# An identity matrix from VectorE and one product, and the later spans' column work moved out of the first span

### What is the reference?

```python
# first layer
in_fts = inlayer2 @ W1.T
f1, f2 = in_fts @ w2 + b2, in_fts @ w3 + b3
logits = adj * (f1[:, None] + f2[None, :])
coefs = softmax(leaky_relu(logits, 0.01) + bias_mat, axis=1)   # bias_mat: -1e9 where adj is 0
x = layernorm(x + coefs @ x)
# second: x = layernorm(x + relu((inv_deg * A') @ x @ W.T + b)), A' = alpha*adj + (1-alpha)*I
# third:  x = layernorm(x + sum over k of coeff[k] * T_k(adj) x @ theta[k]), five orders
# fourth: x = layernorm(x + adj @ x)
```

### What does the change do?

- The identity is no longer made by GpSimd's `affine_select`. VectorE writes the numbers 0 to 127 along the row by doubling, one product with a single column of ones turns a row of them into a column, and VectorE compares the two.
- f rows of pieces 2 to 7 are written to the SBUF region `h`, on all partitions, instead of two rotating rows; the exponentials of these pieces read them there instead of the PSUM bank, so they can come later.
- The subtractions `u_low` of pieces 4 to 7, the extremes (`limits_steps`), the norms of theta (`norm_steps`, `theta_norms`) and their scales leave the first span; pieces 2 and 3 move from tiles 6 and 8 to tiles 23 and 25.
- Squaring and weighing theta moves from GpSimd to ScalarE.
- The first two adjacency loads wait for the first part of in2 instead of the second, the next two for the second part instead of x; the `add_x` transfers are spread further apart.
- The first four tiles' `y_low` come after the weights of tiles 0 and 1 instead of before tile 0.

```diff
@@ gpsimd
             nc.gpsimd.memset(ones[:, :], 1.0).then_inc(ones_ready, 1)
-            nc.gpsimd.memset(ident[:, :], 0.0).then_inc(const_ready, 1)
-            pool.wait_ge(const_ready, 1)
-            nc.gpsimd.affine_select(out=ident[:, :], in_=ident[:, :], compare_op=ALU.not_equal, fill=1.0,
-                                    base=0, pattern=[[-1, P]], channel_multiplier=1).then_inc(const_ready, 1)
...
-            pool.wait_ge(in2_in[1], 16)
+            pool.wait_ge(in2_in[0], 16)
             load_adj(0)
             load_adj(1)
-            pool.wait_ge(x_in[0], 16)
+            pool.wait_ge(in2_in[1], 16)
             load_adj(2)
             load_adj(3)
-            for k in range(1, SPANS):
-                add_x(k - 1)
-                load_adj(2 + 2 * k)
-                load_adj(3 + 2 * k)
-            add_x(SPANS - 1)
...
+            pool.wait_ge(x_in[0], 16)
+            add_x(0)
+            for load in range(4, 8):
+                load_adj(load)
+            add_x(1)
+            load_adj(8)
+            load_adj(9)
+            add_x(2)
             pool.wait_ge(f_row_done, QUADS)
             for load in range(10, LOADS):
                 if load == 14:
-                    theta_squares()
                     pool.wait_ge(y_ready, T)
                 load_adj(load)
+                if load == 11:
+                    add_x(SPANS - 1)
@@ scalar
             def f_row(q):
                 act.wait_ge(f_row_done, q + 1)
+                if q < 2:
+                    nc.scalar.activation(f_row_pair(q), f_row_bank(q)[0:2, :], ACT.Identity, bias=b32_col[0:2, :])\
+                        .then_inc(f_row_ready, 1)
+                else:
+                    nc.scalar.activation(h[:, q * WIDE:(q + 1) * WIDE], f_row_bank(q)[:, :], ACT.Identity,
+                                         bias=b32_col).then_inc(f_row_ready, 1)
...
             f_row(5)
+            e_and_r(3)
+            f_row(6)
+            f_row(7)
+            y_high(3)
+            e_and_r(4)
+            y_high(4)
             u_exp(2)
             u_exp(3)
-            e_and_r(3)
-            y_high(3)
-            f_row(6)
-            f_row(7)
-            e_and_r(4)
-            y_high(4)
+            theta_squares()
             u_exp(4)
             u_exp(5)
-            u_exp(6)
-            u_exp(7)
-            for c in range(1, SPANS):
-                fix_u(c)
+            fix_u(1)
@@ vector
+            step(nc.vector.memset(ident[:, 0:1], 0.0))
+            known = 1
+            while known < P:
+                more = ts(ident[:, known:2 * known], ident[:, 0:known], float(known), None, ALU.add)
+                known *= 2
+                if known < P:
+                    step(more)
+            more.then_inc(index_ready, 1)
+            dve.wait_ge(index_turned, 1)
+            step(nc.vector.tensor_copy(small[:, 0:1], f_turn_bank[:, 0:1]))
+            ts(ident[:, :], ident[:, :], small[:, 0:1], None, ALU.is_equal).then_inc(ident_ready, 1)
...
-            for t in range(QUAD):
-                y_low(t)
-
-            SUM_X_AT = 25
-            U_AT = {6: 2, 8: 3, 14: 4, 15: 5, 18: 6, 20: 7}
+            SUM_X_AT = 27
+            U_AT = {23: 2, 25: 3, T + 2: 4, T + 4: 5, 2 * T + 2: 6, 2 * T + 4: 7}
...
-                    if n == 22:
+                    if n == T + 6:
                         limits_steps()
-                    if n == 24:
+                    if n == T + 10:
                         norm_steps()
...
-                    if n == T + 1:
+                    if n == T + 30:
                         part_scale_steps()
@@ tensor
+            pe.wait_ge(index_ready, 1)
+            mm(f_turn_bank[:, 0:1], ident[0:1, :], ones[0:1, 0:1], start=True, stop=True).then_inc(index_turned, 1)
...
-                    if c == 0 and j == 13:
+                    if c == 1 and j == UNROLL - 1:
                         theta_norms()
```

More of the change, by code:

```diff
@@ L189, in gnn_kernel @@
         ones_ready = sem("ones_ready")
-        pool_step = sem("pool_step")
+        theta_weighed = sem("theta_weighed")
+        index_ready = sem("index_ready")
+        index_turned = sem("index_turned")
+        ident_ready = sem("ident_ready")
         bias_ready = sem("bias_ready")
@@ L296, in gnn_kernel, with f_row_pair @@
         f_turn_bank = bank[7]
+        def f_row_pair(q):
+            return f_rows[q][0:2, :] if q < 2 else h[0:2, q * WIDE:(q + 1) * WIDE]
         EARLY = QUADS - SPAN_TILES // QUAD
@@ L490, in f_row, with u_exp @@
                 act.wait_ge(f_row_done, q + 1)
-                if q >= 2:
[L492 to L499, removed]
-                    act.wait_ge(u_low_ready, q - 1)
-                nc.scalar.activation(u_full[q % 2], f_row_bank(q)[:, :], ACT.Exp, bias=U_BIAS, scale=1.0 - SLOPE)
-                nc.scalar.activation(u_halves[:, q * WIDE:(q + 1) * WIDE, 1], f_row_bank(q)[:, :], ACT.Exp,
-                                     bias=U_BIAS_CUT, scale=1.0 - SLOPE).then_inc(u_high_ready, 1)
+                if q < 2:
[4 more added lines that the diff above has]
+                                         bias=b32_col).then_inc(f_row_ready, 1)
+            def u_exp(q):
+                act.wait_ge(f_row_ready, q + 1)
+                if q >= 2:
+                    act.wait_ge(f_turned, q + 1)
+                    act.wait_ge(u_low_ready, q - 1)
+                piece = slice(q * WIDE, (q + 1) * WIDE)
+                source = f_row_bank(q)[:, :] if q < 2 else h[:, piece]
+                full, cut = (U_BIAS, U_BIAS_CUT) if q < 2 else (R_BIAS, R_BIAS_CUT)
+                nc.scalar.activation(u_full[q % 2], source, ACT.Exp, bias=full, scale=1.0 - SLOPE)
+                nc.scalar.activation(u_halves[:, piece, 1], source, ACT.Exp, bias=cut, scale=1.0 - SLOPE)\
+                    .then_inc(u_high_ready, 1)
             def e_and_r(g):
@@ L530, in fix_u, with theta_squares @@
                 nc.scalar.copy(u_words[0:1, chunk], u_words[32:33, chunk]).then_inc(u_fixed, 1)
+            def theta_squares():
+                act.wait_ge(weights_in[3], 16)
+                act.wait_ge(weights_in[4], 16)
+                nc.scalar.activation(squares[:, 0:D], wt_sb[:, :], ACT.Square).then_inc(squares_ready, 1)
+                for k in range(ORDERS):
+                    last = nc.scalar.mul(th[:, k * D:(k + 1) * D], th[:, k * D:(k + 1) * D], COEFF[k])
+                last.then_inc(theta_weighed, 1)
+                act.wait_ge(theta_weighed, 1)
+                nc.scalar.activation(squares[:, D:], th[:, :], ACT.Square).then_inc(squares_ready, 1)
             f_row(0)
@@ L571, in att_root @@
                 nc.scalar.activation(std[:, :], mv3[:, :, 1], ACT.Sqrt, bias=eps_col[:, :]).then_inc(std_ready, 1)
-            act.wait_ge(part_scale_var, 1)
-            nc.scalar.activation(small[:, 4:6], small[:, 2:4], ACT.Sqrt).then_inc(part_scale_root, 1)
             for c in range(SPANS - 1):
@@ L582, in _ @@
                         .then_inc(att_scaled, 1)
+                if c == 0:
+                    u_exp(6)
+                    u_exp(7)
+                    fix_u(2)
+                elif c == 1:
+                    fix_u(3)
                 act.wait_ge(residual_in, 16 * (c + 1))
@@ L593, in _ @@
                 last.then_inc(att_squared, 1)
+                if c == 0:
+                    act.wait_ge(part_scale_var, 1)
+                    nc.scalar.activation(small[:, 4:6], small[:, 2:4], ACT.Sqrt).then_inc(part_scale_root, 1)
                 act.wait_ge(att_squared, c + 1)
@@ L754, in norm_steps @@
                 nc.vector.reduce_max(small[:, 6:7], bank[7][:, D:WIDE], AX.X)
-                step(nc.vector.reduce_max(small[:, 7:8], bank[3][:, 0:2 * D], AX.X))
+                step(nc.vector.reduce_max(small[:, 7:8], bank[6][:, 0:2 * D], AX.X))
                 step(tt(small[:, 1:2], small[:, 6:7], small[:, 7:8], ALU.max))
@@ L845, in _ @@
             r_low(0)
-            for t in range(QUAD):
-                y_low(t)
-            SUM_X_AT = 25
-            U_AT = {6: 2, 8: 3, 14: 4, 15: 5, 18: 6, 20: 7}
+            SUM_X_AT = 27
+            U_AT = {23: 2, 25: 3, T + 2: 4, T + 4: 5, 2 * T + 2: 6, 2 * T + 4: 7}
             COLS_AT = {0: 2, 1: 3, 3: 4, 5: 5, 8: 6, 10: 7}
             R_AT = {1: 1, 4: 2, 8: 3, 12: 4}
-            Y_AT = {1: 4, 2: 6, 4: 8, 5: 10, 6: 12, 7: 14, 9: 16, 10: 18, 11: 20, 12: 22, 13: 24, 14: 26, 15: 28, 16: 30}
+            Y_AT = {0: 0, 1: 2, 2: 4, 3: 6, 4: 8, 5: 10, 6: 12, 7: 14, 9: 16, 10: 18, 11: 20, 12: 22, 13: 24, 14: 26, 15: 28, 16: 30}
             JOIN_AT, SHIFT_AT = 5, {1: 28, 2: 28, 3: 24}
@@ L875, in _ @@
                         alone_low()
-                    if n == T + 1:
+                    if n == T + 30:
                         part_scale_steps()
-                    if n == 2 * T:
+                    if n == 2 * T + 8:
                         flag_steps()
@@ L1179, in turn_f @@
                 for t in range(QUAD):
```

(17 more changed lines are left out.)

### Where does the old version spend its time?

How to read it: one execution, slowest core, us unless ns; L and a number is a source line. 1 busy time by engine, 2 the same in 40 slices (tenths; PEclk the granted TensorE clock), 3 DMA queues, 4 the chain that set the end, 5 groups by cost and what they waited for, 6 DMA issues and landing times.

```text
span 964.4 us, 21831 instructions
## 1 busy us (share of the span) xinstructions
PE 935.3 (97%) x9818; PEld 847.4 (88%) x9818; DVE 432.4 (45%) x996; ACT 147.3 (15%) x409; POOL 57.9 (6%) x95
## 2 busy tenths in 40 slices
PE   8979999997999999999999999999999999999997
PEld 4868999996888888999999999999999999988886
DVE  2989999992546465111122212212223353343233
ACT  4623222243411111000000000000000010000000
POOL 2261422100000000000000000000000000000000
PEclk9989999997999999999999999999999999999999
DMA  9999999930000000000000000000000000000000
GB/s 305 149 117 106 104 106 116 114 50 3 1 1 1 1 2 1 1 1 1 1 1 1 1 2 1 1 1 1 1 1 1 2 1 1 1 12 13 22 23 23
DMA packets 24753, 31.21 MB, mean 32 GB/s; under 512 B 1504, under 2 KB 22496, under 8 KB 24160
## 3 DMA queue, kind: packets, MB, share of 16 engines
q0 software_dynamic: 18416, 20.45, 20.4%
q1 hardware_dynamic: 5968, 9.44, 2.7%
q10 hardware_dynamic: 288, 0.13, 0.1%
HBM read 78.25 MB, written 2.10 MB: 83 GB/s over the span
## 4 chain that ended last, share of the span: by engine, by line
PE 91%; DMA 3%; issue 3%; DVE 2%; POOL 2%; ACT 0%; DVEq 0%; POOLq 0%
PE bank L1382 58%; PE bank L1328 12%; PE bank L1216 5%; PE bank L1214 5%; PE bank L1217 5%; PE bank L1392 3%; DMA work<-x_nodes 3%; DVE work L698 1%; PE bank L1291 1%; PE bank L1305 1%; PE bank L1322 1%; POOL adj L415 1%; POOL th L450 0%; PE bank L1260 0%; PE bank L1200 0%
## 5 line engine op out<-in xcount | busy, mean ns | idle before, releaser
L1382 PE MATMUL bank<-work,adj 128*128 128x256 f16 x5120 | 580.5, 273 | 0.0
L1382 PEld LDWEIGHTS bank<-work,adj 128*128 128x128 fp8e4 x5120 | 501.2, 98 | 56.8 <-DVE work L1072 0.3
L1125 DVE SCALAR_TENSOR_TENSOR h<-bank,scales,h 128x256 f32<-128x256 f32 x64 | 31.0, 484 | 340.3 <-ACT h L666 340.3
L1214 PE MATMUL bank<-xh,work 128*128 (+1 forms) x1024 | 175.7, 220 | 3.8 <-DVE work L698 3.8
L1216 PE MATMUL bank<-xh,work 128*128 (+1 forms) x1024 | 175.6, 220 | 0.0
L1217 PE MATMUL bank<-xh,work 128*128 (+1 forms) x1024 | 175.5, 220 | 0.0
L698 DVE SCALAR_TENSOR_TENSOR work<-h,r_words,adj 128x1024 f32<-128x1024 f32 x128 | 163.7, 1293 | 14.7 <-PE bank L1217 6.5
L1328 PE MATMUL bank<-work,adj 128*128 128x257 f16 x1024 | 118.3, 274 | 0.6 <-DVE work L989 0.6
L1328 PEld LDWEIGHTS bank<-work,adj 128*128 128x128 fp8e4 x1024 | 100.3, 98 | 15.2 <-DVE work L989 0.9
L1214 PEld LDWEIGHTS bank<-xh,work 128*128 128x128 f16 x1024 | 100.5, 98 | 6.2 <-issue 5.9
L1216 PEld LDWEIGHTS bank<-xh,work 128*128 128x128 f16 x1024 | 100.5, 98 | 0.9 <-issue 0.9
(11 more groups left out here) (159 smaller groups left out, 433.6 us busy)
## 6 DMA issues: line engine op xcount, KB each, us to landing
adj<-adj_blocks POOLq DMA_DIRECT2D x64, 256.0 KB, 18.4
adj<-in_t SPq DMA_DIRECT2D x4, 1024.0 KB, 8.7
adj<-x_nodes SPq DMA_DIRECT2D x4, 512.0 KB, 12.8
work<-x_nodes POOLq DMA_DIRECT2D x4, 512.0 KB, 7.5
out<-h SPq DMA_DIRECT2D x7, 256.0 KB, 2.3
tmp<-x_nodes POOLq DMA_DIRECT2D x3, 512.0 KB, 11.4
tmp<-x_nodes SPq DMA_DIRECT2D x1, 512.0 KB, 3.4
th<-theta SPq DMA_DIRECT2D x1, 320.0 KB, 19.9
```

The costliest lines, as they stand in the source:

```text
L1125: last = stt(new_b3[:, 2 * pair:2 * pair + 2, :], sums(n)[pair][:, :, 0, :], scale, low_sums(n, pair), ALU.mult, ALU.add)
L1214: mm(att_acc(c, t), top, y_top, start=(first and t % PER_BANK == 0), stop=False, skip_group_check=True)
L1382: last = mm(sums(n)[u // 2][:, u % 2, :, :].rearrange("p q d -> p (q d)"), adj3[:, j, t * P:(t + 1) * P], src[:, j, :, :].rearrange("p q d ...
```

### How fast was the old version?

| | before |
|---|---|
| median of 3 runs | 965.62 us |
| the profiled execution | 966.22 us |
| its span | 964.4 us |
| PE busy | 935.3 us, 97% |
| VectorE (DVE) busy | 432.4 us, 45% |
| ScalarE (ACT) busy | 147.3 us, 15% |
| GpSimd (POOL) busy | 57.9 us, 6% |
| chain: line 1382 (adjacency times parts, later layers) | 58% |
| chain: lines 1214, 1216, 1217 (products of the first layer) | 5% each |
| chain: transfer of x into `work` (`add_x`) | 3% |

### What happened to the run time?

| | before | after |
|---|---|---|
| median | 965.80 us (4 runs, 965.28 to 967.17) | 956.62 us (4 runs, 955.89 to 957.05) |
| profiled execution, its span | 966.22, 964.4 us | 957.05, 955.3 us |
| first span ends at | 88.2 us | 77.7 us |
| second span takes | 44.4 us | 45.8 us |
| third and fourth take | 44.4 us each | 44.4 us each |

What follows compares the result with a forecast made beforehand. The adjacency load queue was taken to set the first span's end: load 15 at 69.7 us plus weights, products and overlap, given as 74.8 us, 13.4 us earlier; less 1.5 us, gain about 12: 953.7 us, range 948.5 to 960.5 us.

Steps and rivals of the forecast that it cites:

- this wait of 7.0 us: First span: TensorE stands 7.0 us for theta's squares from GpSimd; the change takes this out, about 7 us.
- three things that hold the first span back: First span: GpSimd's late start, TensorE's wait for theta's squares, VectorE's extra work; about 5, 7 and 5 us, not simply additive.
- VectorE's relief: First span: VectorE, nearly without gaps, carries u pieces, extremes and norms; taking them out is about 5 us.
- The early start: Kernel start: GpSimd sits at affine_select until 10.81 us, first weights start at 21.23 us; removing this is about 5 us.
- the load queue: First span: adjacency loads, full all the time at 2.56 us a load; starting earlier moves later landings little.
- the landing of load 15: First span's end: tiles 30 and 31 need load 15, landed at 69.7 us; the span then ends at 74.8 us.
- 2 us for overlap: First span's end: about 2 us for imperfect overlap, added after load 15, two weights and 1.4 us of products.
- The cost in the second span: Second span: VectorE gets extremes, norms and two u pieces without lead, residuals land nearer their need; 1.5 us taken off.
- the theta products only move: Theta's products: they only move, with no cost of their own put in the forecast.
- The other side: First layer: early loads starve first tiles, VectorE stalls spans 1 to 3; 12 us lost plus 3, 969 us; slower 0.03.

### Why was the prediction right, and where it was not?

**The main cause: TensorE no longer waits for theta's squares.** The prediction had this wait of 7.0 us as one of three things that hold the first span back. With theta's part alone put into the kernel before, the first span ended 6.6 us earlier, at 81.6 instead of 88.2 us, and the kernel took 959.9 us where the kernel before took 966.6 us beside it. That is most of the first span's 10.5 us. The wait itself, with theta's products behind it, is 4.8 us of the 6.6 us: so much earlier VectorE began the weights of tile 19. Another 1.6 us are theta's norm steps, which left VectorE with it. Before, GpSimd squared theta behind its loads, TensorE stood still, VectorE then ran out of free weight slots and idled for 4.1 us, and the granted clock was 0.50 from 57 to 60 us.

**VectorE's relief.** The prediction had about 5 us for u pieces, extremes and norms on VectorE, with the note that the parts don't simply add. The norms are the 1.6 us above. The kernel with the whole change but the identity, which GpSimd made as before, ended its first span at 77.9 us, 3.7 us earlier than with theta's part alone. With theta's part alone VectorE had almost no gap from 50 to 80 us (busy for 19.79 of the 20 us from 60 us), so that work taken off it is the likely source of the 3.7 us; the u pieces, the extremes and the other order of the x loads were not tested apart.

**The early start.** The prediction put about 5 us at the start and said that the load queue would keep most of it. The first weights came 4.1 us earlier, but the load that tile 24 needs was seen to land at 62.7 us instead of 62.0 us. With the identity put back on GpSimd the kernel took 956.25 us against 956.62 us: the early start is worth nothing, as the queue keeps all of it. The step held. With three accumulating loads of x out of the queue, the first span ended 1.6 us earlier, which shows that the queue was the wall at tile 24, and VectorE a wall 1.7 us behind it. By the Trainium skill, "DMA: Bandwidth & Descriptors", section "Anatomy of one DMA — SWDGE (gpsimd) path", the moving part of a transfer is its bytes over 436 GB/s. An estimate from that for one adjacency load, 1 MB on the fp32 side, is 2.4 us; the issues at 65.21, 67.74 and 70.18 us are 2.5 us apart, so this trace agrees.

**The step that failed: the landing of load 15 as what ends the first span, 74.8 us by the prediction, 77.7 us measured.** The prediction added the last two weights, one tile's products and 2 us for overlap to the landing of load 15 at 69.7 us. These terms add up to 75.7 us and not to 74.8 us, so 0.9 us of the miss is the addition. The other 2.0 us are the path. Load 15 landed by 70.2 us, close to the forecast, but VectorE began the weights of tile 30, the first that needs it, only at about 72.2 us. The trace after shows another chain: load 12 by 62.5 us, tiles 24 to 27 with a u piece, the 1.93 us reduction of x, tile 28's weights until 71.1 us, four tiles of products at 1.39 us, and 0.93 us of closing products. The reduction and the closing products, 2.9 us together, were not in the sum, which had only the 2 us for overlap in their place. With the reduction replaced by a short copy the first span ended 1.8 us earlier. This is the larger part of why the gain was 9.2 us and not 12 us. The total stayed inside the range although this step was wrong, because the miss was small beside the range's 12 us.

**The cost in the second span** was forecast as 1.5 us for VectorE's moved work and late residuals, and measured as 1.35 us; "the theta products only move" was wrong as a step. They left a span in which TensorE had been waiting and entered one in which it is always busy, where the chain carries them with 1.34 us. But with the products moved back into the first span, the second was no shorter, as VectorE's moved work then held it. With theta's part alone, where VectorE had less moved work and waited for TensorE, the second span was 1.35 us longer too. So there are two causes of about equal size, and either suffices. The residuals cost nothing yet: in the fourth span VectorE waited 1.1 us for the statistics behind the third residual without TensorE noticing. They are the next wall: when the first span was made 1.8 us shorter, the fourth took 44.9 instead of 44.4 us.

**The other side** that was named, starved first tiles and stalls that give back all 12 us, did not come: between 10 and 90 us of the changed kernel VectorE waits 3.5 us for adjacency loads by the profile's naming, and 5.3 us with the 1.8 us before tile 24; before it was 3.2 us. These waits did not keep the first span from ending 10.5 us earlier.

### What carries over to other kernels?

A start-up delay is worth what is left of it at the first fixed time behind it: find the transfer that lands at the same time in both versions, and ask how late the engines reach it. Work "moved, not removed" is free only where its new place has idle time on that same engine, and when two engines both lose their slack there, undoing one shows nothing. Before an instruction is taken off an engine, look at the idle time that precedes it: it may belong to the engine's first such work, wherever that stands, and then it can move to the next one.

### What did the hardware show that was not expected?

- In the kernel before, GpSimd idles about ten microseconds before its first computing instruction other than a memset, and again before another kind: 9.73 us before affine_select at the start of the kernel before, nothing before its tensor_tensor at 50.6 us, 9.64 us before its reduction over partitions at 108.2 us. With affine_select gone but the squares still on GpSimd, it was 10.45 us before the squares, and the kernel 4.3 us slower. In the changed kernel, where the reduction over partitions is the only such work, just 0.20 us stands before it. So both parts of the change belong together: the identity can leave GpSimd without a loss only because the squares leave it too. The Trainium skill, "GPSIMD Engine Reference", section "2.1 Instruction dispatch", says that the first call to freshly loaded code pays a load of about 6 us without an instruction of its own in the profile. These traces have a wait without an instruction of its own too, but a longer one, 9.6 to 10.5 us in these two kernels. That it is code loading was not tested here.
- The same turn from the first to the second layer cost TensorE, with unchanged instructions there, 6.57 us of idle time in the changed kernel and 3.32 us in the one with theta's products moved back into the first span, before the same four transposes; in the one with the identity on GpSimd it was 3.21 and 2.60 us in two pieces. Between the first two, the shorter idle time and the higher clock that follows (1.00 instead of 0.80 in the window from 222 to 232 us) make most of a difference of 4.5 us, half of the whole change. The idle time stands behind a branch on a flag. Each of these numbers is from one execution, and how far the idle time varies between executions of one kernel is not shown; but all four times with theta's products moved back (952.24 to 953.80 us) lie below all four of the changed kernel (955.89 to 957.05 us). What in a kernel decides it is open; a difference of some microseconds between two edits should first be looked for there.
